# Value projection of the second attention: plain fp32 products of unsplit weights

**Profiler page.** How to read it: one execution, slowest core, us unless ns; L and a number is a source line. 1 busy time by engine, 2 the same in 40 slices (tenths; PEclk the granted TensorE clock), 3 DMA queues, 4 the chain that set the end, 5 groups by cost and what they waited for, 6 DMA issues and landing times.

```text
span 145.3 us, 2968 instructions; the slowest of 8 cores (144.0 to 145.3 us)
## 1 busy us (share of the span) xinstructions
PE 133.9 (92%) x925; PEld 105.4 (73%) x925; DVE 95.8 (66%) x379; ACT 84.9 (58%) x251; POOL 76.7 (53%) x96
## 2 busy tenths in 40 slices
PE   5798999999999999998999998999999998999930
PEld 3285754443689999988899987778889887979710
DVE  1041993116764676989889898776986377688773
ACT  4049167874697212657556569866675477886400
POOL 3019999345798975898977976234533133010000
PEclk9999999999999888899999999999999999999996
DMA  4989899922466710000000000993000000000101
GB/s 103 221 259 302 179 230 332 338 92 72 145 144 184 197 60 0 5 0 0 2 5 0 2 0 11 281 320 153 0 7 0 0 0 5 2 0 0 36 7 36
DMA packets 6776, 13.55 MB, mean 93 GB/s; under 512 B 868, under 2 KB 1768, under 8 KB 6504
## 3 DMA queue, kind: packets, MB, share of 16 engines
q1 hardware_dynamic: 6328, 12.96, 30.4%
q10 hardware_dynamic: 432, 0.39, 1.1%
HBM read 13.09 MB, written 0.26 MB: 92 GB/s over the span
## 4 chain that ended last, share of the span: by engine, by line
PE 78%; DVE 6%; DMA 6%; ACT 3%; issue 3%; SPq 1%; POOL 0%; DVEq 0%; ACTq 0%
PE s_bank L1111 9%; DMA stage<-w_b_dram 6%; PE t_bank L1122 5%; PE qk_bank L118 4%; PE o_bank L1141 3%; PE y_bank L118 3%; PE y_bank L120 3%; PE y_bank L119 3%; PE qk_bank L119 3%; PE qk_bank L120 3%; PE v_bank L118 3%; PE v_bank L120 3%; PE v_bank L119 3%; PE v_bank L1019 3%; PE y_bank L1141 3%
## 5 line engine op out<-in xcount | busy, mean ns | idle before, releaser
L399 POOL TENSOR_TENSOR w_lo<-stage,w_hi 128x512 fp32r<-128x512 f32 x24 | 30.1, 1281 | 17.3 <-ACT w_hi L455 17.2
L526 ACT ACTIVATE pt_b<-t_bank 128x128 f32<-128x128 f32 (+1 forms) x32 | 10.5, 328 | 18.5 <-PE t_bank L1122 18.4
L413 POOL TENSOR_TENSOR arena<-arena,rows_b 128x256 f32<-128x256 f32 x16 | 9.9, 618 | 20.1 <-DVE rows_b L735 20.1
L503 ACT ACTIVATE arena<-arena,rows_b 128x128 f32<-128x128 f32 (+1 forms) x32 | 14.5, 454 | 6.2 <-DVE rows_b L729 6.0
L712 DVE SCALAR_TENSOR_TENSOR qk_ring<-qk_bank,cols,consts 128x256 f32<-128x256 f32 x32 | 13.3, 476 | 5.1 <-PE qk_bank L120 5.1
L424 POOL TENSOR_TENSOR rot<-qk_ring 128x384 f32<-128x384 f32 x16 | 16.2, 1010 | 0.0
L723 DVE CUSTOM_DVE_ANT_0 arena<-s_bank,consts 128x128 f32<-128x128 f32 (+1 forms) x32 | 11.3, 354 | 6.4 <-PE s_bank L1111 3.2
L406 POOL TENSOR_TENSOR w_lo<-stage,w_hi 128x256 fp32r<-128x256 f32 x16 | 11.7, 733 | 6.8 <-ACT w_hi L462 6.8
L455 ACT ACTIVATE w_hi<-stage 128x512 fp32r<-128x512 f32 x24 | 13.9, 627 | 1.7 <-DMA stage<-w_b_dram 1.6
L712 DVE SCALAR_TENSOR_TENSOR qk_ring<-v_bank,cols,consts 128x256 f32<-128x256 f32 x32 | 13.2, 476 | 0.0
L1122 PE MATMUL t_bank<-consts,arena 128*128 128x128 f32 x48 | 11.6, 295 | 1.1 <-ACT arena L510 0.5
(11 more groups left out here) (263 smaller groups left out, 391.1 us busy)
## 6 DMA issues: line engine op xcount, KB each, us to landing
stage<-w_b_dram SPq DMA_DIRECT2D x32, 256.0 KB, 4.5
arena<-w_moe_dram SPq DMA_DIRECT2D x2, 1024.0 KB, 10.9
qk_ring<-rows_dram SPq DMA_DIRECT2D x1, 640.0 KB, 5.9
consts<-consts_dram SPq DMA_DIRECT2D x1, 456.0 KB, 7.3
arena<-xt_dram SPq DMA_DIRECT2D x1, 256.0 KB, 4.1
arena<-w_a_dram SPq DMA_DIRECT2D x1, 256.0 KB, 6.2
xs<-x_dram SPq DMA_DIRECT2D x1, 256.0 KB, 6.3
arena<-w_out_a_dram SPq DMA_DIRECT2D x1, 256.0 KB, 6.5
```

The lines of the kernel that those rows point to most:

```text
L399: pool.tensor_tensor(w_lo[:, region(c)], stage[c % NSTAGE][:, :], w_hi[:, region(c)].bitcast(F32), ALU.subtract).then_inc(w_lo_done, 1)
L503: act.activation(probs_b[:, i, 0:n], probs_b[:, i, 0:n], ACT.Exp, bias=neg_max_b[:, i:i + 1], scale=SCALE_B, accum_out=row_sum_b[:, i:i + ...
```

**Old kernel.**

- time, median of 3 runs: 146.82 us (146.62 to 147.06)
- time of the profiled execution: 147.09 us
- its span on the slowest core (core 7): 145.3 us (cores 144.0 to 145.3)
- TensorE (PE) busy: 133.9 us, 92% of the span
- VectorE (DVE) busy: 95.8 us, 66%
- ScalarE (ACT) busy: 84.9 us, 58%
- GpSimd (POOL) busy: 76.7 us, 53%
- chain of waits: TensorE 78%, VectorE 6%, DMA 6%, ScalarE 3%
- mean granted TensorE clock of the cores: 0.965 to 0.985

**Reference program.**

```
x = layernorm(x + attention_A(x))
h = layernorm(x, ln1_w, ln1_b)
q = h @ wq + bq;  k = h @ wk + bk;  v = h @ wv + bv     # 16 heads of 128: 256 x 2048 each
q, k = rope(q), rope(k)
a = softmax(causal(q @ k.T / sqrt(128))) @ v @ wo + bo
x = layernorm(x + (x + a + moe(layernorm(x + a))))      # in outline
```

**Modification.** The weights of the values are loaded, unsplit, into a buffer `w_v` of their own, after the first eight staged chunks, each with a semaphore of its own. The value product is one fp32 matmul for each chunk, of `ht` and `w_v`. For that the normalised rows are also written whole to `ht` in SBUF (before, they were written to PSUM and read from there for the split); the rounded rows are computed from the transposed rows a second time. The value products wait for `ht` alone, no more for `ht_lo`. The staged chunks are now queries and keys (16) and output (8), and the places of the casts and of three loads move with them. The wide masks of attention A move within `w_hi`.

```diff
-O_AT = V_CH + QK_CH
+O_AT, V_AT = QK_CH, QK_CH + O_CH
-WIDE_AT = 21
+WIDE_AT = 13
...
+        w_v = sb("w_v", [P, V_CH * WCH])
...
+        v_in = [sem(f"v_in{i}") for i in range(V_CH)]
...
                 for c in range(O_AT + NSTAGE):
                     load_chunk(c)
+                    if c == NSTAGE - 1:
+                        for v in range(V_CH):
+                            sp.dma_start(w_v[:, region(v)], w_b[:, (V_AT + v) * WCH:(V_AT + v + 1) * WCH]).then_inc(v_in[v], 16)
...
                 def split_ht_high(tile):
 
                     affine(tile, "ln1", xt_bank[tile], xt_psum, ht_act)
-                    act.wait_ge(ht_act, 2 * tile + 1)
-                    act.activation(ht_hi[:, 0, tokens(tile)], xt_bank[tile][0][:, P:2 * P], ACT.Copy).then_inc(ht_act, 1)
+                    act.activation(ht_hi[:, 0, tokens(tile)], xt_bank[tile][0][:, 0:P], ACT.Identity, bias=col("ln1_b"),
+                                   scale=col("ln1_w")).then_inc(ht_act, 1)
...
-                    dve.wait_ge(ht_dve, 2 * tile + 1)
-                    dve.tensor_copy(ht_hi[:, 1, tok], xt_bank[tile][1][:, P:2 * P]).then_inc(ht_dve, 1)
+                    dve.tensor_scalar(ht_hi[:, 1, tok], xt_bank[tile][1][:, 0:P], col("ln1_w", 1), col("ln1_b", 1), ALU.mult,
+                                      ALU.add).then_inc(ht_dve, 1)
                     for k, done, n in ((1, ht_dve, 2 * tile + 2), (0, ht_act, 2 * tile + 2)):
                         dve.wait_ge(done, n)
-                        dve.tensor_tensor(ht_lo[:, k, tok], xt_bank[tile][k][:, P:2 * P], ht_hi[:, k, tok].bitcast(F32), ALU.subtract)\
+                        dve.tensor_tensor(ht_lo[:, k, tok], ht[:, k, tok], ht_hi[:, k, tok].bitcast(F32), ALU.subtract)\
                            .then_inc(ht_lo_done, 1)
...
                 def project_v(tile, b, cs=range(KC)):
                     if cs[0] == 0:
-                        pe.wait_ge(ht_lo_done, KC * (tile + 1))
+                        pe.wait_ge(ht_act, 2 * tile + 1)
+                        pe.wait_ge(ht_dve, 2 * tile + (2 if b == 1 else 1))
...
                     for c in cs:
                         w = region(KC * b + c)
-                        pe.wait_ge(w_lo_done, KC * b + c + 1)
-                        ins = three_passes(pe, vp_bank[tile][b][:, :], ht_hi[:, c, tokens(tile)],
-                                           ht_lo[:, c, tokens(tile)], w_hi[:, w], w_lo[:, w], start=(c == 0),
-                                           stop=(c == KC - 1))
+                        if tile == 0:
+                            pe.wait_ge(v_in[KC * b + c], 16)
+                        ins = pe.matmul(vp_bank[tile][b][:, :], ht[:, c, tokens(tile)], w_v[:, w], start=(c == 0),
+                                        stop=(c == KC - 1), skip_group_check=True)
...
-X_AFTER, COLS_AFTER = 11, 13
-
-ACT_EARLY, ACT_AT = [range(0, 2), range(2, 6), range(6, 11)], {3: (11,), 7: (12,), 11: (13,)}
-ACT_LATE = [range(14, 16), range(16, 18), range(18, 20), range(20, 21), range(21, 24)]
+X_AFTER, COLS_AFTER = 8, 9
+
+ACT_EARLY, ACT_AT = [range(0, 2), range(2, 5), range(5, 8)], {3: (8,), 7: (9,), 11: (10,)}
+ACT_LATE = [range(11, 12), range(12, 13), range(13, 14), range(14, 15), range(15, 16)]
```

More of the change, by code:

```diff
@@ L350, in out_region @@
         def out_region(h):
-            at = V_CH * WCH + h * C
+            at = h * C
             return slice(at, at + C)
@@ L484, in affine @@
                     act.wait_ge(psum_done, tile + 1)
-                    dst = banks[0][:, P:2 * P] if name == "ln1" else ht[:, 0, tokens(tile)]
-                    act.activation(dst, banks[0][:, 0:P], ACT.Identity, bias=col(name + "_b"), scale=col(name + "_w"))\
+                    act.activation(ht[:, 0, tokens(tile)], banks[0][:, 0:P], ACT.Identity, bias=col(name + "_b"), scale=col(name + "_w"))\
                        .then_inc(done, 1)
@@ L686, in affine @@
                     dve.wait_ge(psum_done, tile + 1)
-                    dst = banks[1][:, P:2 * P] if name == "ln1" else ht[:, 1, tokens(tile)]
-                    dve.tensor_scalar(dst, banks[1][:, 0:P], col(name + "_w", 1), col(name + "_b", 1), ALU.mult, ALU.add)\
+                    dve.tensor_scalar(ht[:, 1, tokens(tile)], banks[1][:, 0:P], col(name + "_w", 1), col(name + "_b", 1), ALU.mult, ALU.add)\
                        .then_inc(done, 1)
@@ L1091, in project_qk @@
                         pe.wait_ge(res_done, 1)
-                    pe.wait_ge(w_lo_done, V_CH + h + 1)
+                    pe.wait_ge(w_lo_done, h + 1)
                     if h >= 2:
@@ L1096, in project_qk @@
                         for c in range(KC):
-                            at = (V_CH + h) * WCH + (j * KC + c) * HSB
+                            at = h * WCH + (j * KC + c) * HSB
                             ins = three_passes(pe, qkp_bank[h % 2][:, j * T:j * T + T], w_hi[:, at:at + HSB], w_lo[:, at:at + HSB],
@@ L1402 @@
         "consts": consts,
-        "w_b": np.concatenate([wv_b, wqk_b, to_partitions(f["wo"], C)], axis=1),
+        "w_b": np.concatenate([wqk_b, to_partitions(f["wo"], C), wv_b], axis=1),
         "w_moe": np.concatenate([to_partitions(f[name], C) for name in ("we1", "we2")], axis=1),
```

**Predicted.** TensorE was taken to bound the stretch from 38.1 us on, running nothing but products. The terms +2.6 - 0.5 - 0.4 - 1.2 = +0.5 us gave 147.3 us, range 145.5 to 148.7 us.

**After the run.** The kernel now needs 1.7% more time.

The changed kernel takes 149.62 us (median; 149.37 to 150.04), the kernel before 146.94 us in the same comparison: a ratio of 1.0171, 95% interval 1.0143 to 1.0200. The change makes the kernel 1.7% slower, about 2.5 us. The forecast was 147.3 us, with 148.7 us as the upper end of its range. In some executions of the later runs two or more cores of a die had a mean granted clock of only 0.82 to 0.86, and the kernel took 157.8 us and more; their times are left out, and where the text says so the cores of a die without such a core are read instead.

The account below looks back on a forecast made before the run.

Parts of the forecast that it names:

- Sixteen chunks at +0.16 us add 2.6 us: Value products on TensorE: one 0.86 us fp32 product replaces three single passes, 0.70 us together, for each chunk; 2.6 us added.
- ScalarE's and GpSimd's lost work gains nothing: From 38.1 us on, TensorE waits for neither engine, so GpSimd's 10 us less and ScalarE's fewer casts count nothing.
- An earlier start gives 0.5 us back: Values need no rounded copy or low half, so they start at about 37.3 instead of 38.1 us; 0.5 us counted back.
- 0.4 us vanish where the chain goes over to VectorE, near 63 us: Near 63 us the chain of waits passes to VectorE; some 0.4 us of the added time should vanish there.
- A shorter low-clock stretch gives 1.2 us back: Dense single passes begin near 44.4 us; 6 of 15 us at 0.81, between 46 and 62 us, go; 1.2 us back.
- The strongest other side, 145.6 us with the low stretch gone: The low clock of 46 to 62 us stays away; 2.9 us return instead of 1.2; 145.6 us; no separate chance given.
- 148.5 us if the clock does not change: Case in which the granted clock does not change at all: the kernel takes 148.5 us; no separate chance given.

**Why the change made the kernel slower, and the forecast too low.**

**The main cause.** Each of the 16 value products, one chunk of 128x512 weights for one tile of tokens, went from three single-pass products of 0.23 us to one plain fp32 product of 0.86 us, and all 16 lie on TensorE's own path: 16 x 0.16 = 2.6 us, where the kernel became 2.5 us slower. With the three passes and their waits put back and all else of the change kept, the kernel took 146.26 us, against 146.29 us for the kernel before on the same chip, while the changed kernel took 148.23 against 146.18 us. The 10 us of low halves that GpSimd no longer computes, the casts that ScalarE no longer makes and the different loads are worth nothing that can be measured: the ratio of that run is 1.0001, interval 0.9972 to 1.0030.

The Trainium skill, FP8 and Floating Point Precision, TensorE Precision Notes, says that a true fp32 product takes four passes through the array. At the low clock the traces agree: 1.05 us against 0.79 us for three passes, a ratio of 1.33. At full clock it was 0.86 us against 0.70 us, a ratio of 1.23, as the single pass of 0.23 us is a little longer than a quarter of the fp32 product (0.215 us). What holds the single pass back at full clock no run shows.

Point by point:

- *Sixteen chunks at +0.16 us add 2.6 us.* Right at full clock: the form alone in the kernel before cost 2.6 us, in the one execution in which every core kept a mean clock of 0.98 or more, and in the median spans of such dies in the other four. But two of the eight blocks ran at a granted clock of 0.81, where the trace of the kernel before shows 0.26 us for a single-pass product, 0.79 us for three, and that of the changed kernel 1.05 us for a chunk: +0.26 us, not +0.16 us, 0.4 us more for four chunks. I took one price for all; the trace of before had the single passes at both clocks, and the plain fp32 product of 128x512 at full clock only.
- *ScalarE's and GpSimd's lost work gains nothing.* Right to within 0.3%, or 0.4 us, by the run with the three passes put back.
- *An earlier start gives 0.5 us back.* The size was right by luck, in part. The start itself gave 0.29 us, counted from the same fp32 product ahead (2.85 us after its start instead of 3.14 us). More was not to be had: the output projection of attention A held TensorE until 37.81 us before, 0.29 us ahead of the first value product at 38.10 us, and the changed kernel starts its values the moment that projection ends. The other 0.27 us I had not thought of: after the wait of before, the first single pass took 0.50 us instead of 0.23 us, and without a gap nothing of the kind is paid. Together they are 0.56 us.
- *0.4 us vanish where the chain goes over to VectorE, near 63 us.* Wrong. From head 0 to head 12 the two kernels took 28.49 and 28.51 us, and 28.2 to 28.3 us each where the clock was 1.00 throughout: nothing was made up. The likely reason, argued and not tested apart: VectorE there works on what TensorE's query products and scores hand it, and these came later by 1.5 us (head 0 at 56.45 us instead of 54.92 us), so its work came later by as much. With fp32 products for tile 0 alone, the path from the first value product to the last product was 1.07 us longer, though all of tile 0 lies ahead of this stretch.
- *A shorter low-clock stretch gives 1.2 us back.* Wrong, and the largest error: nothing came back. I took the low stretch to follow the dense single-pass stream, which began at 44.56 instead of 38.10 us. It did not: the clock fell between 46 and 48 us before and between 46 and 47 us after, and it stayed low until 62 us on one die and 55 us on the other before, and until 61 us and 52 us after. The plain fp32 products did not put it off. In both kernels TensorE had been busy without a gap from the first value product on, whatever its form.
- *The strongest other side, 145.6 us with the low stretch gone.* This was wrong even on its own condition. Where the granted clock was 1.00 throughout, the changed kernel was still 1.2% to 1.7% slower. The sum took 15.3 us at 0.81 to cost 15.3 x 0.19 = 2.9 us. The path from the first value product to the last product is 100.25 us with that stretch (38.10 to 138.35 us, kernel before) and 99.0 us without, both in the changed kernel with the three passes put back and in the kernel before with its normalised rows set to zero: 1.25 us. Of this, 0.94 us lies between the first query product and head 0, where TensorE is busy throughout (10.74 against 9.80 us): about 8 us at 0.81, which the sum priced at 1.5 us, but the single passes became only 13% longer (0.233 to 0.262 us) where the clock alone would make them 23% longer. The other 7 us at 0.81 lie behind head 0 and cost 0.24 us (28.49 against 28.25 us to head 12). From about 58 us on TensorE has gaps at full clock (7.52 us busy from 53 to 61 us, against 8.00 us at the low clock), so that the low clock fills gaps there instead of moving the end.
- *148.5 us if the clock does not change.* This was the case that came, and it was still too low, by the 0.4 us of the low-clock price and the 0.4 us that VectorE did not make up.

What the sum should have been: 16 chunks at +0.16 us, 2.6 us; 0.4 us more for the four at the low clock; 0.55 us back for the start without a gap; nothing back for VectorE or for the clock. That gives about 2.4 us. The path from the fp32 product ahead of the values to the last product grew by 2.46 us (103.39 to 105.85 us), and the ratio of 1.0171 is 2.5 us.

What stays open: why the low stretch came on all cores in both traces of the first comparison and not in the later traces, where the cores that are compared kept 1.00 there, and what starts it. With zero rows the clock was 1.00 as well, on a chip on which it was 1.00 with the real rows too, so this decides nothing.

**What to carry to other kernels.**

An fp32 product in place of three single passes saves splits on other engines and makes the product 23% longer at full clock, 33% longer at 0.81. Where TensorE is busy throughout, as here, the splits were free and the trade loses. Price each added instruction at the granted clock of the stretch in which it will run, and from rows of the same form: the low clock made the plain fp32 products 22% longer and the single passes 13%. Count slack behind a delay only if the engine that has it does not wait for the delayed work. Where TensorE has gaps a low clock costs less still (0.24 us for 7 us here): compare the same steps of cores with and without it before you count on a refund.

**What the runs showed of the hardware.**

The granted clock fell to 0.81 of the full 2.4 GHz, between its two levels of 1.2 and 2.4 GHz, on all cores of a die within 1 us of each other, and rose within 1 us too, and the length of the stretch was one of two kinds: about 6 to 8 us or about 15 us. In the trace of the kernel before die 0 had the short one and die 1 the long one, in that of the changed kernel the other way round. Two stretches of the kernel before, core 0 of die 0:

```profile
46.00:53.00 7.00, 7.00 (x44) 6.50 (x43) 5.83 (x16) 1.14 (x3) 6.65 (x8) 0.85 0.64 165
53.00:61.00 8.00, 7.61 (x64) 6.90 (x63) 5.82 (x23) 3.99 (x13) 5.50 (x8) 0.95 0.01 2
```

and core 4 of die 1 of the changed kernel:

```profile
46.00:53.00 7.00, 7.00 (x40) 5.55 (x40) 5.10 (x13) 0.90 (x2) 4.34 (x6) 0.83 0.33 77
53.00:61.00 8.00, 7.55 (x59) 6.17 (x58) 5.87 (x23) 3.06 (x10) 4.55 (x7) 1.00 0.00 0
```

Both have most of the second stretch at full clock. The changed kernel's die 1, with 9 us less at the low clock than its die 0, ended 1.0 us earlier (146.3 against 147.3 us in the median of its cores); in the kernel before 7 us less were worth 0.2 us (144.5 against 144.7 us). On the path from the first value product to the last product the longer stretch cost 0.8 us in the changed kernel (103.0 against 102.2 us) and 0.3 to 0.4 us in the kernel before (99.8 to 99.9 against 100.2 to 100.3 us). The Trainium skill, TensorE: Matmul & The Clock Gate, Seeing it yourself, describes a current limit that takes a whole die to 13/16 of the clock; 13/16 is the 0.81 of these rows, and they show it die by die. The later runs differ in this: in some executions two cores of a die had a mean clock of 0.82 for the whole run and the other two 0.98 or more (in the changed kernel with the three passes put back, spans of 159.0 and 158.3 us beside 143.2 and 143.7 us).
